# The first group of a decoder's self-attention in two halves, with later loads, and a reordered seam into its cross-attention

### What is the reference?

```python
# H = 128 features, NH = 16 heads, D = 8
q, k, v = [_split_heads(_lin(hidden_states, W, b)) for W, b in ((Wq, bq), (Wk, bk), (Wv, bv))]
scores = jnp.einsum('bhsd,bhtd->bhst', q, k) * SCALE
ctx = jnp.einsum('bhst,bhtd->bhsd', jax.nn.softmax(scores, axis=-1), v)
output = _lin(_merge_heads(ctx), Wo, bo)
# the same softmax of rq = output @ Wrq over two past states, the mean of the two:
recursive_output = _merge_heads(rctx).mean(axis=0)
gate = jax.nn.sigmoid(_lin(jnp.concatenate([output, recursive_output], axis=-1), Wg, bg))
output = output * (1.0 - gate) + recursive_output * gate
...
x = _layernorm(x + L0_attn(x))
x = _layernorm(x + L0_xattn(x, ctx_1024, ctx_1024))   # 16 heads again, keys and values from ctx_1024
x = _layernorm(x + L0_ffn(x))                          # then three more stages of the same form
```

### Which lines change?

- Group 0 is projected, split and spread as two halves of 256 tokens (batches 0 and 1, then 2 and 3), each in its own PSUM bank. The loads of x are halved too. ACT spreads the first half's keys; SP spreads the first half's queries and both parts of the second half. Slots 0 and 1 wait for the first half only, slot 2 for the second.
- The loads for the past states, the output projection and the later weights are issued at steps 4, 5 and 9 of SP's order, not at 0 to 4.
- Projections of group 1 move from the ends of slots 0 and 1 to places inside slots 1 and 2, and the first scores of batch 0 from the start of slot 2 to the end of slot 1.
- At the seam, the value projections of cross batches 0 and 1 move from steps 4 and 8 of the last pair to steps 14 and 15, the last residual sum comes ahead of a maximum on DVE, and the loads of the cross context come after the rows and the load of the first pair.

```diff
@@ -308,10 +308,11 @@
     s.own("set_", "memset zero zero_rest bias warm")
+    s.own("first_", "x")
     s.own("past_", "proj hi rest mid lo kt v_proj v")
...
     s.own("cross_", "x_norm keep x_turned x_t out_prod out stats")
-    s.own("one_", "kv0 kv1")
+    s.share([("first_", "qt=96 kt=96"), ("one_", "kv0 kv1")])
     s.own("rq_", "proj hi rest mid lo")
@@ -321,7 +322,8 @@
     for which in ("q_", "k_"):
-        s.share([(ph + which, "proj=4 hi=4 rest=4 mid=4 lo=4") for ph in ("self_", "cross_")])
+        s.share([("first_" + which, "proj=1 hi=1 rest=1 mid=1 lo=1")]
+                + [(ph + which, "proj=4 hi=4 rest=4 mid=4 lo=4") for ph in ("self_", "cross_")])
     s.own("ln1_", "aggr ln")
@@ -368,11 +370,19 @@
+def first_half(name):
+
+    return slice(0, PAIR) if name.startswith("first_") else slice(PAIR, 2 * PAIR)
+
+
 def split_bank(c, name, g):
+    if g == 0 and name in ("first_q_", "first_k_", "self_q_", "self_k_"):
+        bank = {"first_q_": 6, "first_k_": 4, "self_q_": 7, "self_k_": 5}[name]
+        return c.banks[:, bank, 0:PAIR]
     if name in ("cross_k_", "cross_q_") and g < 2 or name in ("self_out_", "rq_") and g == 3:
         return c.misc
-    return c.score_banks[0] if g == 0 and name == "self_k_" else c.proj_bank
+    return c.proj_bank
@@ -497,8 +507,15 @@
         if half == 0 and i % 4 == 0:
-            pe.wait_ge(*s.after(ph + "qt%d" % gp, 96 * (g // 2 + 1)))
-            pe.wait_ge(*s.after(ph + "kt%d" % gp, 96 * (g // 2 + 1)))
+            if i or cross:
+                pe.wait_ge(*s.after(ph + "qt%d" % gp, 96 * (g // 2 + 1)))
+                pe.wait_ge(*s.after(ph + "kt%d" % gp, 96 * (g // 2 + 1)))
+            else:
+                pe.wait_ge(*s.after("first_qt", 96))
+                pe.wait_ge(*s.after("first_kt", 96))
+        if half == 0 and i == 2 and not cross:
+            pe.wait_ge(*s.after("self_qt0", 96))
+            pe.wait_ge(*s.after("self_kt0", 96))
         if half or i:
@@ -524,6 +541,7 @@
                 pe.wait_ge(*s.after("load_rows", 16 * (1 + NP_PAST)))
+                pe.wait_ge(*s.after("self_k_rest", 1))
         if half or i:
@@ -640,17 +658,21 @@
         pe.wait_ge(*s.after("load_first", c.n_load_first * 16))
-        project_q(0)
-        project_k(0)
+        for name, landed in (("first_", "first_x"), ("self_", "self_x0")):
+            pe.wait_ge(*s.after(landed, 16))
+            for n, which in enumerate(("q_", "k_")):
+                project(name + which, 0, c.w_qk[:, n, :], c.xk_T[:, 0, first_half(name)])
         pe.wait_ge(*s.after("load_turn", c.n_load_turn * 16))
...
     def slot(t):
-        if 0 <= t - 2 < B:
+        if (0 if cross else 1) <= t - 2 < B:
             scores(t - 2, 0)
...
             lead(t, 0)
+        if not cross and t == 1:
+            window(0)
         if lead and t == SELF_SLOTS - 1:
@@ -662,6 +684,8 @@
             scores(t - 2, 1)
+        if not cross and t == 2:
+            window(1)
         if t < B:
@@ -674,9 +698,12 @@
             project_v(t)
-        window(t)
+        if cross or t >= 2:
+            window(t)
         if 0 <= t - 2 < B:
             values(t - 2, 1)
+        if not cross and t == 1:
+            scores(0, 0)
         if t < B:
@@ -771,12 +798,15 @@
         act.wait_ge(*s.after("load_first", c.n_load_first * 16))
-        high_of("q", 0, 0)
-        middle_act(c, act, "self_q_", 0, c.qk_parts[:, 0], c.left[:, 0, :])
-        high_of("k", 1, 0)
-        middle_act(c, act, "self_k_", 0, c.qk_parts[:, 1], c.left[:, 1, :])
-        act.wait_ge(*s.after("set_zero", 2))
-        spread_rows(c, act, "self_k_", 0, c.KT[:, 0], c.qk_parts[:, 1], K_ORDER, "self_kt0")
+        for name in ("first_", "self_"):
+            over = first_half(name)
+            for n, which in enumerate(("q_", "k_")):
+                high(c, act, name + which, 0, bias[:, n:n + 1], c.qk_parts[:, n, :, over])
+            for n, which in enumerate(("q_", "k_")):
+                middle_act(c, act, name + which, 0, c.qk_parts[:, n, :, over], c.left[:, n, over])
+            if name == "first_":
+                act.wait_ge(*s.after("set_zero", 2))
+                spread_rows(c, act, "first_k_", 0, c.KT[:, 0, :, over], c.qk_parts[:, 1, :, over], K_ORDER, "first_kt")
@@ -785,15 +815,19 @@
             copy_x(2)
-        if t:
+        if t and (cross or t > 2):
             window(t - 1)
...
             rows(t - 1)
+        if not cross and t == 1:
+            window(0)
         if tail:
...
             exp(t - 2, 1)
+        if not cross and t == 2:
+            window(1)
         if 0 <= t - 3 < B:
@@ -894,18 +928,22 @@
     def begin():
-        rest_of("q", 0, 0)
-        low_dve(c, dve, "self_q_", 0, c.qk_parts[:, 0], c.left[:, 0, :])
-        rest_of("k", 1, 0)
-        low_dve(c, dve, "self_k_", 0, c.qk_parts[:, 1], c.left[:, 1, :])
+        for name in ("first_", "self_"):
+            over = first_half(name)
+            for n, which in enumerate(("q_", "k_")):
+                rest(c, dve, name + which, 0, bias[:, n:n + 1], c.qk_parts[:, n, :, over], c.left[:, n, over])
+            for n, which in enumerate(("q_", "k_")):
+                low_dve(c, dve, name + which, 0, c.qk_parts[:, n, :, over], c.left[:, n, over])
     def slot(t):
+        if tail:
+            tail(t, 0)
         if t < B:
...
         if tail:
-            tail(t)
+            tail(t, 1)
         if 0 <= t - 3 < B:
@@ -1027,21 +1065,30 @@
     else:
-        load(0)
-        others("first")
+        for name, landed in (("first_", "first_x"), ("self_", "self_x0")):
+            b = first_half(name).start // P
+            sp.dma_start(c.xk_T[:, 0, first_half(name)].rearrange("p (b t) -> p b t", b=2),
+                         x_T[b:b + 2].rearrange("b p t -> p b t")).then_inc(s[landed], 16)
+            if name == "first_":
+                others("first")
         load(1)
         sp.wait_ge(*s.after("set_zero", 2))
-        queries(0)
+        over = first_half("first_")
+        spread_rows(c, sp, "first_q_", 0, c.QT[:, 0, :, over], c.qk_parts[:, 0, :, over], Q_ORDER, "first_qt")
         others("rows")
-    for t in range(4 if cross else 0, B + 2):
+        over = first_half("self_")
+        spread_rows(c, sp, "self_q_", 0, c.QT[:, 0, :, over], c.qk_parts[:, 0, :, over], Q_ORDER, "self_qt0")
+        spread_rows(c, sp, "self_k_", 0, c.KT[:, 0, :, over], c.qk_parts[:, 1, :, over], K_ORDER, "self_kt0")
+        queries(1)
+        load(2)
+        keys(1)
+    for t in range(4, B + 2):
         if t % 4 == 2 and t < 12:
...
             others(t)
-        if t == 0 and not cross:
-            load(2)
         if t == 4:
@@ -1227,9 +1274,9 @@
             return
-        if k in (4, 8):
-            self.claim("cross_v", k // 4)
-            x.project_v(k // 4 - 1)
+        if k in (14, 15):
+            self.claim("cross_v", k - 13)
+            x.project_v(k - 14)
         if k in (7, 8, 9, 10):
@@ -1462,18 +1509,19 @@
             return
-        if k in (5, 9):
-            x.add_v_bias(k // 4 - 1)
+        if k in (14, 15):
+            x.add_v_bias(k - 14)
         if k in (7, 8, 9, 10):
...
-    def in_cross(self, t):
+    def in_cross(self, t, place):
         n = NPAIR - 1
-        if t == 2:
+        if (t, place) == (2, 1):
             self.dve.wait_ge(*self.s.after("rec_norm", 2 * n + 1))
             self.normalise(n, 1)
-        if t == 4:
+        if (t, place) == (4, 0):
             self.add_residual(n)
+        if (t, place) == (4, 1):
             self.statistics(n)
@@ -1568,11 +1616,12 @@
     queries(1)
-    more(-1)
     for n in range(NPAIR):
...
         loads(n)
+        if n == 0:
+            more(-1)
         if n in (2, 4):
@@ -2866,14 +2915,12 @@
                         sp.dma_start(c.rKT[62 + past:P:64], a["past_rows"][past]).then_inc(s["load_rows"], 16)
-                elif step == 0:
+                elif step == 4:
                     load_all(sp, load_past, "load_past")
-                elif step == 1:
+                elif step == 5:
                     load_all(sp, load_out, "load_out")
-                elif step in (2, 3):
-                    load_all(sp, load_prep[3 * (step - 2):3 * (step - 1)], "load_prep")
-                elif step == 4:
-                    load_all(sp, load_prep[6:], "load_prep")
+                elif step == 9:
+                    load_all(sp, load_prep, "load_prep")
                 elif step == 12:
...
```

### What did one profiled run look like?

How to read it: one execution, slowest core, us unless ns; L and a number is a source line. 1 busy time by engine, 2 the same in 40 slices (tenths; PEclk the granted TensorE clock), 3 DMA queues, 4 the chain that set the end, 5 groups by cost and what they waited for, 6 DMA issues and landing times.

```text
span 588.3 us, 14034 instructions
## 1 busy us (share of the span) xinstructions
PE 514.1 (87%) x5226; PEld 280.3 (48%) x5226; DVE 453.1 (77%) x1017; ACT 332.1 (56%) x574; POOL 216.8 (37%) x333
## 2 busy tenths in 40 slices
PE   2488888899999999999988888779999989999875
PEld 0255554233333333333334555554543468888764
DVE  4467777888998898989864588768667859977667
ACT  2056666477877878778766566561110264547742
POOL 7113211701112322340224443254253287967243
PEclk9999999799999999999999899999999999999878
DMA  5445330040002113030302043026755700010001
GB/s 145 116 129 145 106 80 16 20 131 2 20 2 75 36 40 95 2 96 5 90 16 74 21 111 100 12 65 226 257 156 185 268 18 2 2 35 20 2 20 53
DMA packets 46558, 44.04 MB, mean 75 GB/s; under 512 B 6998, under 2 KB 37462, under 8 KB 46486
## 3 DMA queue, kind: packets, MB, share of 16 engines
q1 hardware_dynamic: 44476, 42.01, 24.3%
q10 hardware_dynamic: 2016, 1.15, 0.8%
HBM read 25.18 MB, written 1.18 MB: 45 GB/s over the span
## 4 chain that ended last, share of the span: by engine, by line
PE 64%; DVE 11%; ACT 9%; issue 5%; DMA 4%; POOL 4%; SPq 2%; ACTq 1%; DVEq 0%; POOLq 0%
PE banks L1177 12%; PE banks L1157 7%; ACT probs L706 5%; PE banks L551 5%; PE banks L1800 5%; PE banks L1092 5%; PE banks L459 5%; PE banks L534 3%; DMA past_mem<-gates 2%; DVE rec_negmax L1406 2%; PE banks L1188 2%; DVE shared L1923 2%; PE banks L509 1%; PE banks L2600 1%; DVE negmax L850 1%
## 5 line engine op out<-in xcount | busy, mean ns | idle before, releaser
L1406 DVE TENSOR_REDUCE rec_negmax<-banks 128x2 bf16<-128x512 f32 x256 | 165.4, 687 | 24.0 <-PE banks L1092 21.7
L1299 ACT ACTIVATE probs<-banks 128x1024 f32<-128x1024 f32 x128 | 131.1, 1025 | 48.1 <-PE banks L1157 47.1
L850 DVE TENSOR_REDUCE negmax<-banks 128x8 bf16<-128x1024 f32 x64 | 78.2, 1221 | 45.1 <-PE banks L509 45.0
L1092 PE MATMUL banks<-shared 62*128 62x512 bf16 x256 | 96.0, 393 | 4.7 <-DVE rec_negmax L1406 4.3
L1157 PE MATMUL banks<-shared 64*128 64x256 bf16 x512 | 97.2, 277 | 0.7 <-DMA shared<-rec_neg_T 0.7
L706 ACT ACTIVATE probs<-banks 128x1024 f32<-128x1024 f32 x64 | 65.5, 1024 | 32.8 <-PE banks L534 32.7
L1177 PE MATMUL banks<-probs,past_mem 128*32 128x256 f32 x1024 | 82.4, 393 | 1.3 <-ACT o_T L1306 1.3
L1157 PEld LDWEIGHTS banks<-shared 64*128 64x128 bf16 x512 | 30.1, 94 | 69.9 <-issue 64.2
L1800 PE MATMUL banks<-shared,w_r 128*128 128x512 f32 x128 | 60.0, 604 | 2.2 <-DVE shared L1923 2.1
L551 PE MATMUL banks<-probs,shared 128*32 128x128 f32 x1024 | 41.7, 281 | 21.5 <-ACT probs L706 21.4
L1923 DVE TENSOR_TENSOR shared<-past_mem,out_T 128x512 f32<-128x512 f32 x64 | 42.9, 690 | 14.0 <-DMA past_mem<-gates 13.0
(11 more groups left out here) (260 smaller groups left out, 972.6 us busy)
## 6 DMA issues: line engine op xcount, KB each, us to landing
past_mem<-gates SPq DMA_DIRECT2D x64, 256.0 KB, 4.8
shared<-qk_parts SPq DMA_DIRECT2D x90, 128.0 KB, 2.5
shared<-past_mem SPq DMA_DIRECT2D x30, 128.0 KB, 2.6
xk_T<-in_x_T SPq DMA_DIRECT2D x4, 256.0 KB, 3.2
shared<-rec_neg_T SPq DMA_DIRECT2D x64, 2.0 KB
xk_T<-in_ctx_T SPq DMA_DIRECT2D x4, 256.0 KB, 3.2
Y<-in_x SPq DMA_DIRECT2D x4, 256.0 KB, 2.9
w_r<-in_w_r SPq DMA_DIRECT2D x4, 256.0 KB, 3.5
```

The lines of the kernel that those rows point to most:

```text
L850: nc.vector.tensor_reduce(c.negmax[:, i % 2, :].rearrange("p (r j) -> p r j", r=2)[:, :, 4 * half:4 * half + 4], c.max_pair.rearrange("p ( ...
L1092: self.nc.tensor.matmul(c.max_banks[r], c.QT[64 * r:64 * r + 62, g % 2, j, off:off + P], c.rKT[64 * r:64 * r + 62, j, :], start=True, stop ...
L1299: nc.scalar.activation(c.probs[:, i % 4, :], c.score_pairs[i % 2], ACT.Exp, scale=HEAD_SCALE)\
L1406: self.nc.vector.tensor_reduce(out, c.max_banks[r].rearrange("p (a t) -> p a t", a=NP_PAST), AX_X, ALU.max, negate=True).then_inc(s["rec_m ...
```

### How fast was the old version?

| what | value |
| --- | --- |
| time, median of 3 runs | 592.47 us (585.48 to 594.47) |
| the profiled execution | 590.08 us, span 588.3 us, mean granted clock 0.979 |
| PE busy | 514.1 us, 87% |
| DVE busy | 453.1 us, 77% |
| ACT busy | 332.1 us, 56% |
| chain that ended last | PE 64%, DVE 11%, ACT 9%, issue 5%, DMA 4% |

### What did the forecast say?

PE was taken to bound most of the kernel, but not its head. Gains of 4.5 us at the head and 2 us at the seam, 6.5 us, from 591.5 us gave 585 us, range 578 to 591.

### Faster or slower?

The edit saved 0.72% of the run time.

The changed kernel took 584.91 us (median of 20 runs, 580.78 to 591.29) and the kernel before 588.26 us (20 runs, 585.48 to 594.47). The ratio is 0.9928 with a 95% interval of [0.9907, 0.9949], or 4.2 us of 588.26; it is an estimate of its own and not the quotient of the two medians, which lie 3.35 us apart. A second series on another occasion gave 0.9903 [0.9869, 0.9938].

A forecast was written before the change was run, and what follows sets the result against it.

The forecast's parts named there:

- the level before: Whole kernel before the change: true time taken near 591.5 us, between the profiled run and the median.
- 6.5 us were to be gained: Whole kernel: 4.5 us at the head and 2 us at the seam, all on PE's path.
- The first scores start about 4 us earlier: Head: with halves, keys' issues start near 8.7 us, end near 12.6, land near 15.5; first scores about 4 us earlier.
- the halves bring this: Head: half-size conversions, queries and keys alternating, fewer bytes and no other loads behind them bring the 4 us.
- One to two us more in slots 0 to 2: Group 1's two projections, 1.9 us each, move into PE's waits for maxima, worth 1 to 2 us more.
- then some given back: Slot 4 needs group 1's keys, which come less early than the slots do, so some gain is lost.
- 4.5 forecast: Head: net gain of 4.5 us, estimated at slot 4.
- Two us at the seam: Seam: waits of 1.65 us for the residual sum and 0.50 us for a value bias go nearly whole: 2 us.
- Later weights land well before use: Weight loads issued later: they still land well before use; no size given.
- the moved context loads are worth nothing: Cross context loads, issued later: worth about nothing.
- The strongest way to the other side: Head: second half lands after slot 1, stalls slot 2 some 5 us, group 1 late, clock dips; about 596 us.

The follow-up runs named there:

- the head's part alone: Kernel before plus all of the change at the head (group 0 in halves, later loads, new places in slots 1 and 2), seam as it was; 585.99 us, ratio 0.9928.
- the seam's part alone: Kernel before plus only three seam moves: value projections to steps 14 and 15, last residual sum ahead of a maximum, cross context loads later; 586.28 us, ratio 0.9954.

### Why the prediction met the time, and which of its steps missed

**The cause of the measured gain.** Waits of TensorE on its own path were cut. The wait for the landing of the first keys fell from 10.53 to 6.82 us, and the first scores started 4.45 us earlier, of which 3.2 us lasted to the seam. At the seam two waits for value biases (1.07 and 0.50 us) and the one for the last residual sum (1.65 us) went. With the head's part alone the kernel took 585.99 us against 589.7 (ratio 0.9928, interval 0.9887 to 0.9969), with the seam's part alone 586.28 (0.9954, 0.9916 to 0.9992). Their profiled spans were 3.9 and 3.4 us shorter than before; 1.3 us of each are a low clock at the seam that the profile of the kernel before had and theirs had not (told of below). The full change was faster by 4.2 us by the ratio in one series (0.9928, medians 584.91 against 588.26) and by 0.97% in a second (0.9903, medians 583.65 against 588.76). The new order of the projections within the first slots and the context loads were not run alone.

**The time.** 585 us was forecast and 584.91 measured, but that close a hit is luck, as two misses cancel: the level before was taken as 591.5 us and was 588.26, and 6.5 us were to be gained where the ratios give 4.2 and about 5.7 us (0.97% of 588.76), and the medians 3.4 and 5.1. The assumed level came from three runs that spread over 9 us and the profiled one.

**The first scores start about 4 us earlier, the keys' transfers being issued from 8.7 us and landed near 15.5: right.** They started at 15.13 us and not at 19.58, 4.45 us earlier, with issues from 7.73 us and the last landing at 15.00 us, and in a second profile at 14.09 us. The first projection itself started 0.74 us earlier, which was not foreseen.

**That the halves bring this, with the loads only out of the keys' way: right for the first scores, but the loads' main use was missed.** With the halves and the loads back in their early place the first scores were early by 5.25 us, as much as with the loads late (4.45 and 5.49 us). The last transfer of the keys took 2.8 us to land there, against 3.7 and 2.7 us with the loads late. With only the loads moved and the group whole, the first scores started 2.03 us earlier, and the last transfer of the keys, twice the size, took 3.6 us to land and not 5.0. By the Trainium skill, "DMA: Bandwidth & Descriptors", section on queues, rings and completion order, an engine takes turns between the queues that have work; the whole group's keys agree with that, while the halves' keys show no such cost. What the later loads do in the full change is to let the second half go out in time. With the loads early, ScalarE waited 4.26 us for its transfers, and at slot 4 only 0.55 us of lead was left, so the 3.1 to 3.8 us there need both.

**One to two us more in slots 0 to 2, as group 1's projections fill waits for maxima, then some given back: this is the step that failed.** The lead grew from 4.45 to 5.47 us by slot 2, in the forecast range, but it was borrowed. From the first scores of slot 0 to those of slot 3 TensorE's idle time was 4.1 us before and 4.4 us after (4.3 in the second profile): no waiting was saved. These are slots 0, 1 and 2 as windows, from first scores to first scores (window, length, busy us of PE, PEld, DVE, ACT and POOL with counts, granted clock, DMA share, GB/s), in the kernel before:

```profile
19.58:24.68 5.10, 3.78 (x21) 1.70 (x21) 2.65 (x3) 0.04 (x1) 0.00 (x0) 1.00 0.13 29
24.68:30.19 5.51, 4.18 (x30) 2.10 (x31) 3.30 (x4) 0.79 (x2) 1.76 (x2) 1.00 0.42 111
30.19:34.79 4.60, 3.16 (x71) 2.17 (x69) 3.31 (x4) 2.97 (x5) 1.77 (x2) 1.00 0.41 102
```

and in the changed kernel:

```profile
15.13:19.20 4.07, 2.16 (x21) 1.28 (x21) 2.64 (x3) 0.00 (x0) 0.00 (x0) 1.00 0.43 110
19.20:24.72 5.52, 4.51 (x31) 2.12 (x31) 3.30 (x4) 1.97 (x3) 1.19 (x2) 1.00 0.26 66
24.72:30.23 5.51, 4.08 (x70) 2.35 (x71) 3.30 (x4) 2.34 (x4) 2.02 (x3) 1.00 0.62 172
```

Slot 0 got 1.03 us shorter because a projection left it (busy 3.78 to 2.16 us, idle 1.32 to 1.91), slot 1 changed one projection for the other and kept its 5.5 us, and slot 2 got 0.9 us longer because the second projection came in (busy 3.16 to 4.08 us, idle 1.44 to 1.43). So the gain of the first slots was given back in slot 2: the lead was 4.56 us at slot 3, and 3.76 at slot 4 (3.88 and 3.10 in the second profile), against 4.5 forecast. For the giving back the transfers of group 1's keys were named, but TensorE waits for no transfer ahead of slot 4: they landed at 34.45 us and not at 38.99, 0.9 us before its scores, and 4.5 us earlier, more than the slots.

TensorE waits 1.43 us in slot 2 for a maximum, which on VectorE stands behind the remainder of group 1's keys, which stands behind ScalarE's exponential and conversion: the new place of the projection makes this chain. The kernel before waited 0.69 and 0.72 us for exponentials in the same slot. Then the clock falls to 1.2 GHz for most of 30 to 34 us, after a stretch in which TensorE was busy 0.57 us of 2, and the scores of slot 3 take 0.64 us and not 0.39: slot 3 gets 0.8 us longer. That spell stood in all three profiles with the full change's head. With the loads put back early a like stretch (0.58 us of 2, from 32 us on) was followed by a granted clock of 1.00, so what brings the spell about stays open. The windows of the changed kernel's first profile (window, length, busy us of PE, PEld, DVE, ACT and POOL with counts, granted clock, DMA share, GB/s):

```profile
28.00:30.00 2.00, 0.57 (x19) 0.23 (x11) 1.97 (x3) 0.37 (x1) 1.21 (x2) 1.00 0.40 119
30.00:32.00 2.00, 1.93 (x29) 1.30 (x32) 1.09 (x1) 1.16 (x2) 0.55 (x1) 0.55 1.03 260
32.00:34.00 2.00, 2.00 (x32) 1.33 (x23) 0.94 (x4) 0.78 (x1) 0.00 (x0) 0.60 0.94 185
```

**Two us at the seam, from a wait of 1.65 us for the residual sum and one of 0.50 us for a value bias: the terms were right in kind, and their sizes missed both ways.** The profiles gained 3.7 us (1.45 and 2.27). The wait of 0.50 us for a value bias was counted, but not its neighbour of 1.07 us, seven us earlier in the same pair. The wait for the residual sum was worth about 1.0 us and not 1.65, since a new one of 0.50 us for the context came in close behind it. The other 1.3 us of the 2.27 are a spell of low clock (0.58 and 0.57 over 4 us) that the kernel before had just there. A kernel with the head's part alone kept the wait of 1.65 us, had a granted clock of 1.00 behind it, and so got 1.29 us ahead in this slot without any change to it. With the sum alone moved the clock stayed at 1.00 too and the profile gained 2.3 us, but its timings show no gain (ratio 1.0006, interval 0.9968 to 1.0043, so 1.9 us at most).

**Later weights land well before use, and the moved context loads are worth nothing: the first is right, the second unopposed.** The lead stays at 3.68 to 3.70 us from slot 5 to the end of self-attention. Between 105 and 128 us, where the context loads moved, 0.5 us is lost, but 0.4 us also without that move, and with the seam's part alone 0.4 us is won; they were not run alone.

**The strongest way to the other side, a second half that lands late and stalls slot 2 by some 5 us, did not come about, but it exists.** It is what the changed kernel with the loads put back early shows: slot 2 started at 27.00 us and not at 24.72, 0.09 us after the second half's last transfer had landed, and 0.55 us of lead was left at slot 4, not 3.1 to 3.8. The later places of the loads prevent it.

**Where the first profile lost 2.4 us of its lead.** It led by 6.9 us at 395 us and by 4.5 us at the end. A granted clock of 0.58, 0.50 and 0.90 in three 5 us windows from 538 us on is 10.2 us at half clock; a second profile had 0.66, 1.00 and 1.00 there, 3.4 us, and ended 6.9 us ahead. The long spell is the execution's and not the change's.

### What carries over to other kernels?

When a kernel waits at its start for a chain of conversion and transfer, split the first piece, but look first at what else is on the queues: loads that aren't needed yet can cost landing time (1.4 us for the whole group here, nothing for the halves), and they can hold the second piece back until it stalls the engine that reuses its buffer. When one operation is moved to cut a wait, search the same stretch for every wait with the same releaser, and look for what takes the place of the wait: 1.65 us less here brought 0.50 us more just behind. When projections are moved to fill waits, sum the idle time over the whole stretch before and after: here it was 4.1 and 4.4 us, so the lead of the first slots was only borrowed. Compare gains stage by stage through matched instructions of two traces, since a spell of low clock can hide or fake 2 us of an end-to-end span, and compare a stage that was not changed too: 1.3 us were won in one here.

### What did the runs show that I had not expected?

- The clock's low spells move between executions of one kernel. The two profiles of the changed kernel agree near 30 and 105 us and differ at 540 us (10.2 and 3.4 us at half clock). In the kernel with only the sum moved, one from 391 to 396 us cost 1.0 us of lead in a part that is the same as before. By the Trainium skill, "TensorE: Matmul & The Clock Gate", Part 1 on the clock gate, the same kernel counts different numbers of slow (cold) matmuls at its start from run to run. The traces here agree: eight score matmuls took 0.61 us up to 22 us in the first profile of the changed kernel and up to 24 us in the second, and 0.40 us from 24.72 and 27.70 us on. In the kernel before they still took 0.63 us at 30.19 and 0.39 us at 32.33.
- The first projection started at 4.40 to 4.65 us in all five profiles with later loads or halves, and at 5.06 to 5.33 us in the three without, although the issues up to 2.2 us differ little or, with later loads alone, not at all. Its cause is open.
- With the head changed alike, the first scores started at 15.13, 14.09 and 13.97 us, but slot 4 at 35.32, 35.98 and 35.81: the one that started last was first at slot 4. In the second of them the projection of group 1's keys took 1.95 us, in the first 1.12, which is the earlier end of the slow matmuls there. The granted clock reads 1.00 over both stretches, though the matmuls took nearly twice as long in one as in the other.
